# Experts' scores turned once, spread over the partitions by DMA and multiplied on turned tokens, with unread matrix products up to the router

## The chip, the cores and the metric

The kernel runs on one core of a Trainium2 chip. The metric is device time in microseconds (us) of one execution; lower is better. Engines are called PE (TensorE), DVE (VectorE), ACT (ScalarE), POOL (GpSimd) and SP (SyncE, which only issues DMAs here).

## The reference

Two transformer layers on 1,024 tokens of 128 numbers: x = x + block(layernorm(x)) six times. The last three blocks, in order, are self-attention with 16 heads, a depooling block (product with W_in, a bias and depooled context rows), and a mixture of 8 experts with 512 tokens each. The change lies behind the attention:

```python
x = x + _L1_xattn_ref(_layernorm(x, axis=-1), ctx_2048, mask_BxS2_if0, ...)
x = x + _L1_ffn_ref(_layernorm(x, axis=-1), wg, w1, w3, w2)

scores = jax.nn.softmax(xt @ wg, axis=-1)
top_scores, sel = jax.lax.top_k(scores.T, CAPACITY)
token_idx = sel.reshape(-1)
routed = xt[token_idx] * top_scores.reshape(-1, 1)
h = jax.nn.silu(jnp.einsum('ecd,edh->ech', routed, w1)) * jnp.einsum('ecd,edh->ech', routed, w3)
routed_out = jnp.einsum('ech,ehd->ecd', h, w2).reshape(-1, dim)
out = jnp.zeros_like(xt).at[token_idx].add(routed_out)
```

## The kernel before

Tokens lie in 8 tiles (NT) of 128; a half `b` is 4 tiles (TB), or 512 tokens. `y` holds the normalised tokens, tokens in partitions; `yT` holds them turned, features in partitions. Each engine has one hand-written stream of instructions, in which semaphores wait; the order of the work is the order of that code.

**Between attention and experts.** DVE makes the statistics and rows `y` of norm 4 and norm 5 (L1270, L1275, L1287) with ACT's square roots (L898); PE turns `y` (`transpose_y`, L385), ACT copies the turned half to `yT` (L889). For norm 4 PE adds bias (L742), depooled rows (L744) and `yT` times `win` (L750) in banks 2 and 3, and DVE adds them to `x` (`add_psum`, L1385). For norm 5 PE makes the router's logits (L759); DVE and ACT make the softmax `sc8` from them (`s_ready`, L1629).

**Experts.** The kernel computes all 1,024 tokens for each expert and masks at the end. The hidden layer of expert `e` is four units `g = 4e + u` (128 of 256 hidden rows, one half of the tokens); a unit is two products of 128x512 (w1 and w3), which ACT passes through Silu (L1146) and DVE multiplies (L1637). Expert 0 uses unscaled tokens (`unscaled`, L769): PE spreads its scores over the partitions (`spread_scores`, L777), ACT copies them, DVE scales the products (`scaled_unit`, L1645 and L1646), and POOL makes the last product of its four units (`first_product`, L1246). For experts 1 to 7, POOL scales `y` by the expert's scores (`scaled_tokens`, L1237), PE turns the result in bank 0, one half ahead of the units u = 1 and u = 2 of the expert before (`turn_ys`, L786), ACT copies it to `ysT` (two slots), and `hidden` (L801) multiplies it. Between the units stand eight rounds of a threshold search: DVE compares (L1669), PE counts (`count`, L826), DVE narrows (L1680 to L1684). `FREED` and `UNITS` fix where the rounds lie; from round 2 a round is four units and one count. The down products (L817) come at the end, with DVE adding them to `x` (L1655).

SP's last DMAs ahead of the output are the experts' weights (L368 to L370). `keep_busy(n)` (its matmul at L392) issues n bf16 products of 128x512 that nothing reads; it is used ahead of and in the attention.

Of the kernel before, what the change touches and what calls it, by code (L numbers as in the profile page):

```python
# [15 lines left out]
ALU = mybir.AluOpType  # L16
AX = mybir.AxisListType
F32 = mybir.dt.float32
# [3 lines left out]
P = 128  # L22
# [91 lines left out]
def build(nc, x_in, ctx_in, ctxkT_in, xmask_in, lens_in, wqkv0_in, wqk0_in, wo0_in, rf_in, bias0_in, clips_in,  # L114
          wgu_in, wd_in, wqkv1_in, gamma_in, beta_in, win_in, bin_in, gres_in, ginit_in,
          wg_in, w1_in, w3_in, w2_in, const_in, jbits_in, out, parts_dram):
    with ExitStack() as ctx:
# [10 lines left out]
        def cst(name, rows=P):  # L128
# [127 lines left out]
        smask = sb("smask", [P, NT, NE])  # L256
        ys = big[:, 0:2 * NT * P].rearrange("p (k t d) -> p k t d", k=2, t=NT)
        ysT = big[:, 2 * NT * P:4 * NT * P].rearrange("p (k n) -> p k n", k=2)
# [12 lines left out]
            "proj_psum turns_ready frac_ready fabs_ready feat_ready kv_psum kv_ready kvT_psum kvT_ready qo_psum oTs_ready qkvo_psum o_ready oT_psum oT_ready wo_psum "  # L271
            "x0_ready vx_ready sx_psum sx_read nmx_ready lx_ready px_ready pxT_psum pxT_ready ox_psum oxs_ready oxt_psum ox_used x1_ready "
            "clip_exp wq_ready wT_psum wT_ready wdrow_psum wdrow_ready wdb_psum "
# [3 lines left out]
            "scores_psum tw_ready shifted_pool shifted_dve shifted_act oT1_ready o_psum t_psum p_ready pv_done wdb_used out1_ready lno_var lno_std x3_ready "  # L277
            "len_ready cs_psum zeros_ready ends_ready same_ready times_ready step_ready cum_psum csq_ready upd_ready dep_psum dep_ready onehot_ready e_psum "
            "x4_ready lg_psum lgm_ready lge_ready s_ready ge_ready cnt8_psum a0_ready ab0_read h0_ready "
            "eq_ready rank_psum smask_ready ys_ready ysT_psum ysT_ready ab_psum silu_ready h_ready "  # L280
            "w2_psum acc_done out_done").split()}

        experts_in = sem("experts_in")
        heads0_rest = sem("heads0_rest")
        heads_loaded = [sem(f"heads_loaded{b}") for b in range(B)]
# [33 lines left out]
        def _(sp):  # L319
# [58 lines left out]
        def _(pe):  # L378
# [346 lines left out]
            for n in range(2 * NPAIR):  # L725
# [14 lines left out]
            for b in range(B):  # L740

                pe.matmul(bank[2 + b], lhsT=cst("ones", 1), rhs=bin_row, start=True, stop=False)  # L742
                for t in range(TB * b, TB * b + TB):
                    pe.matmul(bank[2 + b][:, (t % TB) * D:(t % TB + 1) * D], lhsT=onehot[:, b, (t % TB) * P:(t % TB + 1) * P],  # L744
                              rhs=depool[:, b, :], start=False, stop=False)
            for b in range(B):
                transpose_y(4, (b,))
# [32 lines left out]

            def turn_ys(e, b):

                pe.wait_ge(s["ys_ready"], e)
                pe.wait_ge(s["ysT_ready"], 2 * e + b)
                for t in range(TB * b, TB * b + TB):
                    last = pe.transpose(bank[0][:, (t % TB) * P:(t % TB + 1) * P], ys[:, e % 2, t, :], ident)  # L786
                last.then_inc(s["ysT_psum"], 1)
# [70 lines left out]
            turn_ys(1, 0)  # L858
            for w in range(2):
                unscaled(3, w)  # L860
            turn_ys(1, 1)
            g = 4
# [16 lines left out]
        def _(act):  # L879
# [241 lines left out]
            act.activation(lg[:, :, :], lg[:, :, :], ACT.Exp).then_inc(s["lge_ready"], 1)  # L1121
            def copy_ysT(e, b):
                act.wait_ge(s["ysT_psum"], 2 * e + b + 1)
                copy(ysT[:, e % 2, b * S:(b + 1) * S], bank[0]).then_inc(s["ysT_ready"], 1)

            act.activation(unread[:, 6:8], clips[:, :], ACT.Silu)
# [3 lines left out]
            for g in range(4):  # L1130
                if g in (1, 2):
                    copy_ysT(1, g - 1)
                act.wait_ge(s["a0_ready"], g + 1)
                act.activation(sg[:, g, :], sg[:, g, :], ACT.Silu).then_inc(s["silu_ready"], 1)
            for g in range(4, 4 * NE):
                e, u = divmod(g, 4)
                if u in (1, 2) and e + 1 < NE:
                    if e == 1:
                        act.wait_ge(s["ab0_read"], 4)
                    copy_ysT(e + 1, u - 1)  # L1140
# [9 lines left out]
        def _(pool):  # L1150
# [15 lines left out]
            pool.wait_ge(y_ready, NT)  # L1166
            pool.memset(vext0[:, :, :, :], 0.0).then_inc(s["zeros_ready"], 1)
            pool.wait_ge(loaded["ctx"], 64)
# [9 lines left out]
            pool.wait_ge(s["v_ready"], NT)  # L1178
            pool.wait_ge(s["zeros_ready"], 1)
            k_sc = fscale[:, :, H16:2 * H16]  # L1180
# [68 lines left out]
            scaled_tokens(1)  # L1249
            first_product(0)  # L1250
            scaled_tokens(2)
            for g in range(1, 4):
                first_product(g)
            for e in range(3, NE):
                scaled_tokens(e)
# [3 lines left out]
        def _(dve):  # L1259
# [123 lines left out]
            def add_psum(b, first_bank, done, step=1):  # L1383
                xs = x[:, TB * b:TB * (b + 1), :]
                dve.tensor_tensor(xs, xs, bank[first_bank + step * b].rearrange("p (t d) -> p t d", t=TB), ALU.add).then_inc(done, 1)  # L1385
            dve.wait_ge(s["wo_psum"], 1)
            add_psum(0, 1, s["x0_ready"], 4)
            dve.wait_ge(s["x0_ready"], 1)
            norm_stats(0)
# [3 lines left out]
            dve.wait_ge(s["wo_psum"], 2)  # L1393
            add_psum(1, 1, s["x0_ready"], 4)
            dve.wait_ge(s["x0_ready"], 2)
            dve.wait_ge(s["wdb_psum"], 1)
# [6 lines left out]
            def x_out(t):  # L1403
# [3 lines left out]
                dve.tensor_tensor(tmp[:, t, :].rearrange("p (h d) -> p h d", h=HX), o[:, :, 0:DX],  # L1407
                                  xrec[:, :].unsqueeze(2).to_broadcast([P, HX, DX]), ALU.mult).then_inc(s["ox_used"], 1)
                dve.wait_ge(s["ox_used"], t + 1)
                dve.tensor_tensor(x[:, t, :], x[:, t, :], tmp[:, t, :], ALU.add).then_inc(s["x1_ready"], 1)  # L1410
                dve.wait_ge(s["x1_ready"], t + 1)
                link(dve.bn_stats(stats[:, t, :], x[:, t, :]))
# [353 lines left out]
```

## Time and profile before

| | us |
|---|---|
| median of 3 runs | 390.33 |
| lowest, highest | 388.24, 393.52 |
| the profiled execution, whole | 389.45 |
| its span, first to last instruction | 387.6 |
| PE busy | 343.1 (88%) |
| DVE, ACT, POOL busy | 284.5, 212.4, 112.8 |

A row of busy time counts an engine as busy also while a product runs at half clock. The chain of waits is followed back from the last instruction, so what stands in it set the end. The router starts about 284 us into the span, the hidden layers of experts 1 to 7 run from 298 to 355 us, the down products until 384 us.

### The profile page before, as it was taken

The numbers are of one execution on the slowest core, as the hardware profiler recorded it, in microseconds if no ns is written. First come the engines' busy times: TensorE is split into PE (matmuls) and PEld (weight loads), VectorE is DVE, ScalarE is ACT, GpSimd is POOL, SyncE is SP. The second block draws the span as 40 slices with busy tenths as digits, with TensorE's granted clock in tenths as the row PEclk, the third lists the DMA queues.
The fourth block names the chain that finished last, engine by engine and source line by source line (L and its number), as shares of the span: only waits on it lengthen the run. The fifth ranks groups of instructions, "written<-read, shape, count | busy, mean of one in ns | idle before, by whom it ended". The sixth has DMA issues, their size and how long they took to land.

```text
span 387.6 us, 6848 instructions
## 1 busy us (share of the span) xinstructions
PE 343.1 (88%) x2384; PEld 212.9 (55%) x2384; DVE 284.5 (73%) x833; ACT 212.4 (55%) x388; POOL 112.8 (29%) x133
## 2 busy tenths in 40 slices
PE   8979977687166978999999999998799999999995
PEld 3523434464023434667667667764556455556995
DVE  5699788497788847878878889966847456655664
ACT  2877724666454627877877877874245343442000
POOL 5520000432047107544544545530016523000000
PEclk9989999999665989999999999999569999999999
DMA  7300000000000045699000000000000000000001
GB/s 239 102 1 3 0 0 2 0 3 2 0 0 0 14 130 103 149 134 286 5 2 3 3 2 0 3 3 2 1 0 0 2 0 0 2 0 2 1 2 54
DMA packets 11360, 12.12 MB, mean 31 GB/s; under 512 B 1812, under 2 KB 9983, under 8 KB 11135
## 3 DMA queue, kind: packets, MB, share of 16 engines
q1 hardware_dynamic: 10735, 11.30, 12.0%
q10 hardware_dynamic: 592, 0.40, 0.4%
q8 instruction: 19, 0.31, 0.4%
q14 instruction: 14, 0.11, 0.1%
HBM read 9.59 MB, written 2.10 MB: 30 GB/s over the span
## 4 chain that ended last, share of the span: by engine, by line
PE 71%; DVE 20%; ACT 6%; issue 3%; POOL 1%; DVEq 0%; ACTq 0%
PE psum L696 15%; PE psum L801 12%; PE psum L817 7%; PE psum L711 7%; PE psum L686 4%; PE psum L769 2%; PE psum L429 2%; DVE y L1287 2%; PE psum L440 2%; PE psum L459 2%; DVE stats L1270 2%; PE psum L396 2%; DVE ring L1566 2%; PE psum L786 2%; PE psum L639 1%
## 5 line engine op out<-in xcount | busy, mean ns | idle before, releaser
L1566 DVE CUSTOM_DVE_ANT_0 ring<-psum,const 128x512 f32<-128x512 f32 x128 | 80.5, 686 | 17.6 <-PE psum L686 17.6
L1093 ACT ACTIVATE big<-psum 128x512 f32<-128x512 f32 x128 | 69.4, 600 | 13.6 <-PE psum L696 11.8
L1230 POOL TENSOR_SCALAR ring<-ring,tmax 128x512 f32<-128x512 f32 x80 | 55.3, 697 | 55.1 <-DVE tmax L1566 55.0
L696 PE MATMUL psum<-const,ring 128*128 128x128 f32 x512 | 66.0, 278 | 0.0
L696 PEld LDWEIGHTS psum<-const,ring 128*128 128x128 f32 x512 | 54.7, 140 | 14.0 <-issue 6.3
L801 PE MATMUL psum<-big,arena 128*128 128x512 f32 x112 | 50.9, 594 | 0.1
L1146 ACT ACTIVATE sg<-psum 128x512 f32<-128x512 f32 x28 | 16.7, 597 | 31.3 <-PE psum L801 31.2
L889 ACT ACTIVATE big<-psum 128x512 f32<-128x512 f32 (+3 forms) x34 | 21.8, 643 | 22.0 <-PE psum L543 7.6
L711 PE MATMUL psum<-big,vpad 128*32 128x256 f32 x512 | 30.9, 382 | 0.5 <-ACT big L1093 0.5
L801 PEld LDWEIGHTS psum<-big,arena 128*128 128x128 f32 x112 | 19.9, 190 | 20.2 <-issue 20.2
L1187 POOL TENSOR_TENSOR big<-big,nmx 128x616 f32<-128x616 f32 x8 | 9.7, 1216 | 61.0 <-DVE nmx L1427 61.0
L1237 POOL TENSOR_TENSOR big<-y,sc 128x1024 f32<-128x1024 f32 x7 | 13.3, 1913 | 47.7 <-DVE tmp L1669 30.0
L1655 DVE SCALAR_TENSOR_TENSOR x<-psum,smask,x 128x128 f32<-128x128 f32 x64 | 18.0, 344 | 10.3 <-PE psum L817 10.3
L1085 ACT ACTIVATE ring<-ring,tmax 128x512 f32<-128x512 f32 x32 | 23.1, 723 | 0.3 <-DVE tmax L1566 0.3
L686 PE MATMUL psum<-big 48*128 48x512 bf16 x128 | 20.4, 384 | 1.6 <-DVE tmax L1566 1.0
L817 PE MATMUL psum<-w,big 128*128 128x128 f32 x192 | 21.7, 275 | 0.0
L817 PEld LDWEIGHTS psum<-w,big 128*128 128x128 f32 x192 | 21.5, 192 | 0.0
L711 PEld LDWEIGHTS psum<-big,vpad 128*32 128x32 f32 x512 | 15.0, 109 | 11.5 <-ACT big L1093 3.3
L889 ACT ACTIVATE yT<-psum 128x512 f32<-128x512 f32 x12 | 7.2, 597 | 18.1 <-PE psum L385 14.4
L1680 DVE SCALAR_TENSOR_TENSOR tmp<-psum,tmp 128x128 f32<-128x128 f32 x7 | 2.0, 292 | 20.3 <-PE psum L826 20.3
L1637 DVE TENSOR_TENSOR big<-psum,sg 128x512 f32<-128x512 f32 x20 | 13.4, 686 | 1.9 <-ACT sg L1146 1.8
L543 PE MATMUL psum<-const,big 128*77 128x128 f32 x64 | 8.8, 280 | 6.4 <-ACT big L991 6.4
(265 smaller groups left out, 589.7 us busy)
## 6 DMA issues: line engine op xcount, KB each, us to landing
arena<-in_w SPq DMA_DIRECT2D x2, 1024.0 KB, 12.3
qk_parts<-arena SPq DMA_DIRECT2D x12, 128.0 KB, 2.1
big<-qk_parts SPq DMA_DIRECT2D x8, 128.0 KB
big<-qk_parts SPq DMA_DIRECT2D x8, 96.0 KB
x<-in_x SPq DMA_DIRECT2D x2, 256.0 KB, 3.7
big<-qk_parts SPq DMA_DIRECT2D x8, 64.0 KB
out_x<-x SPq DMA_DIRECT2D x2, 256.0 KB, 2.3
const<-in_const SPq DMA_DIRECT2D x1, 486.5 KB
```

The costliest lines, as they stand in the source:

```text
L686: pe.matmul(bank[i % 4 + a], lhsT=heads[rows, b, 0, hp, q * P:(q + 1) * P], rhs=heads[rows, b, 1, hp, :], start=True, stop=True).then_inc( ...
L696: last = pe.transpose(bank[4 + i % 3][:, k * P:(k + 1) * P], tw[:, i % 8, k * P:(k + 1) * P], ident)
L711: last = pe.matmul(sums_bank(pair)[at:at + 32, 0:2 * P], lhsT=vpad[:, b * TB + k, 2 * hp + a, :], rhs=pT[:, pair % 2, a, k, :].rearrange(" ...
L801: last = pe.matmul(bank[2 + 2 * (g % 3) + w], lhsT=ww[:, e, c * P:(c + 1) * P], rhs=ysT[:, e % 2, b * S:(b + 1) * S], start=True, stop=True)
L817: last = pe.matmul(bank[2 * (e % 4) + b][:, (t % TB) * D:(t % TB + 1) * D], lhsT=hmoe[e][:, c, t * P:(t + 1) * P], rhs=w2[:, e, c, :], sta ...
L889: return act.activation(o, i, ACT.Copy)
L1085: act.activation(tw[:, i % 8, :], tw[:, i % 8, :], ACT.Identity, scale=-1.0, bias=tmax[:, i % 8:i % 8 + 1]).then_inc(s["shifted_act"], 1)
L1093: act.activation(pT[:, pair % 2, i % 2, :, (j // 2) * P:(j // 2 + 1) * P], bank[4 + i % 3].rearrange("p (k n) -> p k n", k=4), ACT.Exp, sc ...
L1146: act.activation(sg[:, u, :], bank[2 + 2 * (g % 3)], ACT.Silu).then_inc(s["silu_ready"], 1)
L1230: pool.tensor_scalar(tw[:, i % 8, :], tw[:, i % 8, :], -1.0, tmax[:, i % 8:i % 8 + 1], ALU.mult, ALU.add).then_inc(s["shifted_pool"], 1)
L1566: dve.tensor_tensor_reduce(out=tw[:, i % 8, :], in0=bank[i % 4], in1=cst("dist")[:, at:at + S], scale=1.0, scalar=-3.0e38, op0=ALU.mult, o ...
L1655: ins = dve.scalar_tensor_tensor(x[:, t, :], bank[2 * (e % 4) + b][:, (t % TB) * D:(t % TB + 1) * D], smask[:, t, e:e + 1], x[:, t, :], AL ...
```

## The change

1. PE turns the scores of all experts once (`turn_scores`, 64x128, bank 7), ACT copies them to `scT`, SP stores `scT` in DRAM and, for each expert 1 to 7, loads its eight rows of 128 scores into all 128 partitions of `spread` (512 KB, one buffer). POOL multiplies `yT` by `spread` straight into `ysT`. The turns on PE (14 times 4) and the copies on ACT (14) are gone. A load is issued when POOL has used `spread` for the expert before; POOL writes a slot when the units of expert e-2 are done.
2. POOL's order: `scaled_tokens(1)`, four `first_product`, `scaled_tokens(2)` and on; before, expert 2's scaling stood behind the first `first_product`.
3. Behind the last turn of attention and up to the router PE gets 28 unread products (`keep_busy`), and bias, depooled rows and input products of the two halves are interleaved.
4. Some semaphores are merged (`x0_ready`, `x1_ready`, `zeros_ready`), with as many waits in place, but `ox_used` is now signalled one DVE addition later.

```diff
+            sp.wait_ge(s["scT_ready"], 1)
+            sp.dma_start(rows_dram.rearrange("t e n -> (t e) n"), scT[:, :]).then_inc(rows_moved, 16)
+            sp.wait_ge(rows_moved, 16)
+            for e in range(1, NE):
+                if e >= 2:
+                    sp.wait_ge(s["tokens_ready"], e - 1)
+                sp.dma_start(spread[:, :].rearrange("p (t n) -> p t n", t=NT),
+                             rows_dram[:, e, :].rearrange("(a t) n -> a t n", a=1).to_broadcast([P, NT, P])).then_inc(rows_moved, 16)
...
             values(NPAIR - 1)
+            keep_busy(2)
             turn_out(NPAIR - 1)
...
+            add_bias(0)
+            keep_busy(5)
+            add_depooled(0)
+            keep_busy(5)
+            transpose_y(4, (0,))
+            add_bias(1)
+            add_input(0)
+            add_depooled(1)
+            transpose_y(4, (1,))
+            keep_busy(4)
+            add_input(1)
+            keep_busy(3)
...
+            def turn_scores():
+
+                pe.transpose(bank[7][0:NE * NT, 0:P], sc8[:, :, :].rearrange("p t e -> p (t e)"), ident).then_inc(s["scT_psum"], 1)
...
-                if 1 <= u <= 2 and e + 1 < NE:
-                    turn_ys(e + 1, u - 1)
-                pe.wait_ge(s["ysT_ready"], 2 * e + b + 1)
+                pe.wait_ge(s["tokens_ready"], e)
...
             transpose_y(5, (0,))
+            keep_busy(3)
             pe.wait_ge(yT_ready, YT0[5] + 1)
             logits(0)
+            keep_busy(6)
             transpose_y(5, (1,))
...
             pe.wait_ge(s["s_ready"], 1)
+            turn_scores()
             for b in range(B):
                 spread_scores(b)
+            pe.wait_ge(s["scT_ready"], 1)
...
+            act.wait_ge(s["scT_psum"], 1)
+            copy(scT[:, :], bank[7][0:NE * NT, 0:P]).then_inc(s["scT_ready"], 1)
...
-                if e >= 3:
-                    pool.wait_ge(s["ysT_psum"], 2 * (e - 1))
-                pool.tensor_tensor(ys[:, e % 2, :, :], y[:, :, :], sc8[:, :, e:e + 1].to_broadcast([P, NT, D]),
-                                   ALU.mult).then_inc(s["ys_ready"], 1)
+                pool.wait_ge(rows_moved, 16 * (e + 1))
+                if e == 2:
+                    pool.wait_ge(s["ab0_read"], 4)
+                elif e >= 3:
+                    pool.wait_ge(s["ab_psum"], 4 * (e - 1))
+                pool.tensor_tensor(ysT[:, e % 2, :], yT[:, :], spread[:, :], ALU.mult).then_inc(s["tokens_ready"], 1)
```

PE's order between attention and router, before (L720 turns the last attention output, L742 bias, L744 depooled rows, L385 turns y, L750 input, L759 logits):

```order
L720 MATMUL psum<-const,sg 128x128 x2
L742 MATMUL psum<-sg,const 128x512
L744 MATMUL psum<-depool,onehot 128x128 x4
L742 MATMUL psum<-sg,const 128x512
L744 MATMUL psum<-depool,onehot 128x128 x4
L385 MATMUL psum<-const,y 128x128 x4
L750 MATMUL psum<-win,yT 128x128 x4
L385 MATMUL psum<-const,y 128x128 x4
L750 MATMUL psum<-win,yT 128x128 x4
L385 MATMUL psum<-const,y 128x128 x4
L759 MATMUL psum<-wg,yT 128x8 x4
```

The same place now (L402 is an unread product, L753 bias, L758 depooled rows, L395 turns y, L765 input); the four L402 to its end are followed by input, three L402, a turn, three L402, logits and six L402:

```order
L730 MATMUL psum<-const,sg 128x128 x2
L753 MATMUL psum<-sg,const 128x512
L402 MATMUL psum<-wguT,ident_bf 128x512 x5
L758 MATMUL psum<-depool,onehot 128x128 x4
L402 MATMUL psum<-wguT,ident_bf 128x512 x5
L395 MATMUL psum<-const,y 128x128 x4
L753 MATMUL psum<-sg,const 128x512
L765 MATMUL psum<-win,yT 128x128 x4
L758 MATMUL psum<-depool,onehot 128x128 x4
L395 MATMUL psum<-const,y 128x128 x4
L402 MATMUL psum<-wguT,ident_bf 128x512 x4
```

Half 1's bias and depooled rows moved behind the turn of half 0, and unread products stand in the gaps.

PE's order from the softmax on, before (L777 spreads expert 0's scores, L769 unscaled units, L826 a count, L786 turns of scaled tokens, L801 hidden units):

```order
L777 MATMUL psum<-const,sc 128x128 x8
L769 MATMUL psum<-yT,arena 128x512 x2
L826 MATMUL psum<-tmp,all_bf 128x128 x8
L786 MATMUL psum<-const,big 128x128 x4
L769 MATMUL psum<-yT,arena 128x512 x2
L786 MATMUL psum<-const,big 128x128 x4
L801 MATMUL psum<-big,arena 128x512 x2
L786 MATMUL psum<-const,big 128x128 x4
```

And now (L811 turns all scores, L805 spreads, L797 unscaled units, L848 a count, L823 hidden units):

```order
L811 MATMUL psum<-const,sc 64x128
L805 MATMUL psum<-const,sc 128x128 x8
L797 MATMUL psum<-yT,arena 128x512 x2
L848 MATMUL psum<-tmp,all_bf 128x128 x8
L797 MATMUL psum<-yT,arena 128x512 x2
L823 MATMUL psum<-big,arena 128x512 x6
L848 MATMUL psum<-tmp,all_bf 128x128 x8
```

Nothing of expert 1's preparation is left on PE; its first unit stands straight behind the unscaled ones.

POOL's order there now (L1255 scales tokens, L1263 is `first_product`); the six rows of L1255 were one behind the first `first_product` and five behind the last:

```order
L1245 TENSOR_SCALAR ring<-ring,tmax 128x512 x80
L1255 TENSOR_TENSOR big<-yT,big 128x1024
L1263 TENSOR_TENSOR big<-big,sg 128x512 x4
L1255 TENSOR_TENSOR big<-yT,big 128x1024 x6
```

Expert 2's scaling moved behind all four first products.

## Rows read from the trace of the kernel before

**Rows 1.** The page: chain by engine; TensorE's granted clock in 40 slices of 9.7 us.

```profile
PE 71%; DVE 20%; ACT 6%; issue 3%; POOL 1%; DVEq 0%; ACTq 0%
PEclk9989999999665989999999999999569999999999
```

**Rows 2.** Chain of waits, in time: start us, us, engine, tile, line, instructions.

```profile
286.43 4.92 PE psum L769 x6
291.35 1.78 PE psum L777 x16
...
297.46 0.44 PE psum L786 x4
297.90 1.72 PE psum L801 x4
...
303.93 0.45 PE psum L826 x8
...
306.15 0.08 issue
306.23 1.95 PE psum L801 x4
...
344.02 6.87 PE psum L801 x16
```

**Rows 3.** Stretches: from:to, length; busy PE, PEld, DVE, ACT, POOL; clock, DMA share, GB/s.

```profile
270.30:280.60 10.30, 8.06 (x32) 5.96 (x30) 9.26 (x41) 2.16 (x5) 0.00 (x0) 0.50 0.00 1
284.00:290.80 6.80, 6.80 (x16) 3.78 (x15) 2.39 (x7) 3.32 (x5) 1.33 (x1) 0.50 0.00 0
```

**Rows 4.** Timeline, two places: start, us, engine, line, operation [idle before].

```profile
134.76 1.89 PE L392 MATMUL psum<-wguT,ident_bf 128*128 128x512 bf16 x8
...
277.26 2.08 PE L750 MATMUL psum<-win,yT 128*128 128x128 f32 x8 [0.69 <-ACT yT L889]
279.57 0.68 DVE L1385 TENSOR_TENSOR x<-x,psum 128x512 f32<-128x512 f32 x1
280.88 1.06 PE L759 MATMUL psum<-wg,yT 128*128 128x8 f32 x8 [0.69 <-ACT yT L889]
284.72 1.71 PE L759 MATMUL psum<-wg,yT 128*128 128x8 f32 x8
287.26 1.28 ACT L1126 ACT_TABLE_LOAD   x1
287.77 0.23 DVE L1629 TENSOR_TENSOR sc<-lg,smx 128x64 f32<-128x64 f32 x1
311.81 1.29 DVE L1637 TENSOR_TENSOR big<-psum,sg 128x512 f32<-128x512 f32 x2
```

**Rows 5.** DMA issues: tile, queue, count, KB each, median us from issue to landing.

```profile
qk_parts<-arena SPq DMA_DIRECT2D x12, 128.0 KB, 2.1
x<-in_x SPq DMA_DIRECT2D x2, 256.0 KB, 3.7
out_x<-x SPq DMA_DIRECT2D x2, 256.0 KB, 2.3
wgu<-in_wgu SPq DMA_DIRECT2D x1, 384.0 KB, 5.0
```

**Rows 6.** Groups by line and shape: count | busy us, mean ns | idle before.

```profile
L1237 POOL TENSOR_TENSOR big<-y,sc 128x1024 f32<-128x1024 f32 x7 | 13.3, 1913 | 47.7 <-DVE tmp L1669 30.0 <-PE psum L786 17.7
L1246 POOL TENSOR_TENSOR big<-big,sg 128x512 f32<-128x512 f32 x4 | 6.1, 1540 | 3.1 <-ACT sg L1134 3.1
L1218 POOL TENSOR_TENSOR x<-x,beta 128x512 f32<-128x512 f32 x2 | 2.5, 1274 | 5.1 <-DVE y L1287 5.1
...
L889 ACT ACTIVATE yT<-psum 128x512 f32<-128x512 f32 x12 | 7.2, 597 | 18.1 <-PE psum L385 14.4
```

**Rows 7.** Stretches in which PE waited and then lost its clock, columns as rows 3.

```profile
20.00:24.60 4.60, 2.63 (x5) 0.89 (x6) 4.60 (x8) 2.67 (x5) 1.61 (x1) 1.00 0.00 0
24.60:28.00 3.40, 3.24 (x6) 0.63 (x6) 3.40 (x9) 2.58 (x5) 0.00 (x0) 0.50 0.01 2
```

More of the change, by code:

```diff
@@ L115, in build @@
           wgu_in, wd_in, wqkv1_in, gamma_in, beta_in, win_in, bin_in, gres_in, ginit_in,
-          wg_in, w1_in, w3_in, w2_in, const_in, jbits_in, out, parts_dram):
+          wg_in, w1_in, w3_in, w2_in, const_in, jbits_in, out, parts_dram, rows_dram):
     with ExitStack() as ctx:
@@ L256, in build @@
         smask = sb("smask", [P, NT, NE])
-        ys = big[:, 0:2 * NT * P].rearrange("p (k t d) -> p k t d", k=2, t=NT)
+        spread = big[:, 0:NT * P]
+        scT = sb("scT", [NE * NT, P])
         ysT = big[:, 2 * NT * P:4 * NT * P].rearrange("p (k n) -> p k n", k=2)
@@ L271, in build @@
             "proj_psum turns_ready frac_ready fabs_ready feat_ready kv_psum kv_ready kvT_psum kvT_ready qo_psum oTs_ready qkvo_psum o_ready oT_psum oT_ready wo_psum "
-            "x0_ready vx_ready sx_psum sx_read nmx_ready lx_ready px_ready pxT_psum pxT_ready ox_psum oxs_ready oxt_psum ox_used x1_ready "
+            "vx_ready sx_psum sx_read nmx_ready lx_ready px_ready pxT_psum pxT_ready ox_psum oxs_ready oxt_psum ox_used "
             "clip_exp wq_ready wT_psum wT_ready wdrow_psum wdrow_ready wdb_psum "
@@ L277, in build @@
             "scores_psum tw_ready shifted_pool shifted_dve shifted_act oT1_ready o_psum t_psum p_ready pv_done wdb_used out1_ready lno_var lno_std x3_ready "
-            "len_ready cs_psum zeros_ready ends_ready same_ready times_ready step_ready cum_psum csq_ready upd_ready dep_psum dep_ready onehot_ready e_psum "
+            "len_ready cs_psum ends_ready same_ready times_ready step_ready cum_psum csq_ready upd_ready dep_psum dep_ready onehot_ready e_psum "
             "x4_ready lg_psum lgm_ready lge_ready s_ready ge_ready cnt8_psum a0_ready ab0_read h0_ready "
-            "eq_ready rank_psum smask_ready ys_ready ysT_psum ysT_ready ab_psum silu_ready h_ready "
+            "eq_ready rank_psum smask_ready scT_psum scT_ready tokens_ready ysT_psum ysT_ready ab_psum silu_ready h_ready "
             "w2_psum acc_done out_done").split()}
         experts_in = sem("experts_in")
+        rows_moved = sem("rows_moved")
         heads0_rest = sem("heads0_rest")
@@ L739, in _, with add_bias, add_depooled @@
             pe.wait_ge(s["tw_ready"], NPSTEP * NPAIR)
-            for b in range(B):
+            def add_bias(b):
                 pe.matmul(bank[2 + b], lhsT=cst("ones", 1), rhs=bin_row, start=True, stop=False)
+            def add_depooled(b):
                 for t in range(TB * b, TB * b + TB):
@@ L745, in _, with add_input @@
                               rhs=depool[:, b, :], start=False, stop=False)
-            for b in range(B):
-                transpose_y(4, (b,))
+            def add_input(b):
                 pe.wait_ge(yT_ready, YT0[4] + b + 1)
@@ L779, in spread_scores @@
                 last.then_inc(s["ysT_psum"], 1)
[L781 to L787, printed above, removed]
+            def turn_scores():
+                pe.transpose(bank[7][0:NE * NT, 0:P], sc8[:, :, :].rearrange("p t e -> p (t e)"), ident).then_inc(s["scT_psum"], 1)
             def hidden(g):
@@ L1121, in _ @@
             act.activation(lg[:, :, :], lg[:, :, :], ACT.Exp).then_inc(s["lge_ready"], 1)
-            def copy_ysT(e, b):
-                act.wait_ge(s["ysT_psum"], 2 * e + b + 1)
-                copy(ysT[:, e % 2, b * S:(b + 1) * S], bank[0]).then_inc(s["ysT_ready"], 1)
+            act.wait_ge(s["scT_psum"], 1)
+            copy(scT[:, :], bank[7][0:NE * NT, 0:P]).then_inc(s["scT_ready"], 1)
             act.activation(unread[:, 6:8], clips[:, :], ACT.Silu)
@@ L1136, in _ @@
                 e, u = divmod(g, 4)
[L1137 to L1140, printed above, removed]
                 act.wait_ge(s["ab_psum"], g + 1)
@@ L1166, in _ @@
             pool.wait_ge(y_ready, NT)
-            pool.memset(vext0[:, :, :, :], 0.0).then_inc(s["zeros_ready"], 1)
+            link(pool.memset(vext0[:, :, :, :], 0.0))
             pool.wait_ge(loaded["ctx"], 64)
@@ L1178, in _ @@
             pool.wait_ge(s["v_ready"], NT)
-            pool.wait_ge(s["zeros_ready"], 1)
             k_sc = fscale[:, :, H16:2 * H16]
@@ L1249, in _ @@
             scaled_tokens(1)
-            first_product(0)
-            scaled_tokens(2)
-            for g in range(1, 4):
+            for g in range(4):
                 first_product(g)
-            for e in range(3, NE):
+            for e in range(2, NE):
                 scaled_tokens(e)
@@ L1384, in add_psum @@
                 xs = x[:, TB * b:TB * (b + 1), :]
-                dve.tensor_tensor(xs, xs, bank[first_bank + step * b].rearrange("p (t d) -> p t d", t=TB), ALU.add).then_inc(done, 1)
+                ins = dve.tensor_tensor(xs, xs, bank[first_bank + step * b].rearrange("p (t d) -> p t d", t=TB), ALU.add)
+                if done is None:
+                    link(ins)
+                else:
+                    ins.then_inc(done, 1)
             dve.wait_ge(s["wo_psum"], 1)
-            add_psum(0, 1, s["x0_ready"], 4)
-            dve.wait_ge(s["x0_ready"], 1)
+            add_psum(0, 1, None, 4)
             norm_stats(0)
@@ L1393, in _ @@
             dve.wait_ge(s["wo_psum"], 2)
-            add_psum(1, 1, s["x0_ready"], 4)
-            dve.wait_ge(s["x0_ready"], 2)
+            add_psum(1, 1, None, 4)
             dve.wait_ge(s["wdb_psum"], 1)
@@ L1407, in x_out @@
                 dve.tensor_tensor(tmp[:, t, :].rearrange("p (h d) -> p h d", h=HX), o[:, :, 0:DX],
-                                  xrec[:, :].unsqueeze(2).to_broadcast([P, HX, DX]), ALU.mult).then_inc(s["ox_used"], 1)
+                                  xrec[:, :].unsqueeze(2).to_broadcast([P, HX, DX]), ALU.mult).then_inc(s["dve_chain"], 1)
+                links[0] += 1
+                dve.wait_ge(s["dve_chain"], links[0])
+                dve.tensor_tensor(x[:, t, :], x[:, t, :], tmp[:, t, :], ALU.add).then_inc(s["ox_used"], 1)
                 dve.wait_ge(s["ox_used"], t + 1)
-                dve.tensor_tensor(x[:, t, :], x[:, t, :], tmp[:, t, :], ALU.add).then_inc(s["x1_ready"], 1)
-                dve.wait_ge(s["x1_ready"], t + 1)
                 link(dve.bn_stats(stats[:, t, :], x[:, t, :]))
@@ L1761 @@
     parts = nc.dram_tensor("qk_parts", (B, 2, 2, 3, DH8, HP, S), BF16, kind="Internal").ap()
-    build(nc, *args, res, parts)
+    score_rows = nc.dram_tensor("score_rows", (NT, NE, P), F32, kind="Internal").ap()
+    build(nc, *args, res, parts, score_rows)
     r = run_bass_kernel_spmd(nc, [arrays], core_ids=[0])
```

4 lines of the change are left out of this document (removed).

## The prediction, made before the changed kernel ran

> **What bounds the kernel now.** I read the chain of waits first: its share by engine says where the end was set, PE 71% and DVE 20% of the span [rows 1]. Then the granted clock on the page: it falls in slices 29 and 30, which are the stretch between attention and router [rows 1]. The busy time by stretch dates that: half clock (1.2 GHz) from 270.3 to 280.6 us and again from 284.0 to 290.8 [rows 3]. Then the timeline, to see who waits for whom there.
>
> Up to 282 us the chain is DVE's: it makes statistics and rows `y` one after the other, and PE only has to deliver in time. The tightest place is the second input product: PE L750 begins at 277.26 and takes 2.08 for two halves' rows of work, to 279.34, and DVE's addition that needs it begins at 279.57 [rows 4], when DVE has finished the rows ahead of it. So a faster PE gains nothing there, but a later one costs at once.
>
> From the router on PE never stops: six instructions of L769 (three products) at half clock take 4.92 us, then L777, then turns (0.44 us a half) and units (1.72 us) without a gap to the end [rows 2]. In that part every us taken from PE is a us of the kernel, as long as nobody else becomes late.
>
> **What is removed from PE.** Expert turns: 14 halves of 0.44 us, 6.2 us in all. Two of them stand ahead of expert 1's first unit, which begins at 297.90, two between it and expert 2's, which begins at 306.23, and ten behind that [rows 2]. ACT loses 14 copies; ACT only waits there, so that is worth nothing.
>
> **What the unread products bring.** 28 products of 512 columns. Eight such took 1.89 us at full clock, the last one's way through included [rows 4]; I count 0.21 to 0.24 each, 6 us in all. They stand in gaps in which PE waits for DVE's rows or ACT's copies (PE is busy 8.06 of 10.3 us there even at half clock [rows 3]), so they are hidden if the clock is full; if it is half, each costs double and so does all around it (rival A). What they can give is the clock. In the first low stretch the path is DVE's, so it gives 0. In the second, logits of the second half would take 1.06 as those of the first half did at full clock, not 1.71 [rows 4], and the product ahead of them, partly in the low stretch, saves some 0.3 more; the scores are there 0.9 us earlier, at 288.0 - 0.9 = 287.1 (L1629 ends at 288.0 [rows 4]). PE ended the logits at 286.43 [rows 2], now at 285.5. Three products L769 then take 3 x 0.86 = 2.6 us, to 288.1, where they took until 291.35 [rows 2]. I take it that the clock holds; the attempt that it doesn't is a rival.
>
> **What the new path to expert 1 costs.** Turn of the scores behind these products: 288.1 + 0.1. ACT's copy of 64x128: 0.3 by estimate (128x512 take 0.60 [rows 6]), with the hand-over 0.4, so `scT` is there at 288.6; the table load of 1.28 us (L1126 [rows 4]) now comes behind it, ends near 290.1, and delays expert 0's score copies to there; DVE's scaling still starts 2 us earlier than before and the unscaled units are ready on PE at 288.2 + 1.8 (L777 [rows 2]) + two units of 1.72 + one count of 0.45 = 293.9.
> Store of 32 KB, not in the trace: the nearest row is 128 KB in 2.1 us, which with 256 KB in 2.3 leaves little that depends on size; the bounds are 1.5 and 2.3 [rows 5]. I take 2.0: landed at 290.7.
> Load of 512 KB in rows of 512 bytes: two loads of 256 KB side by side, same row size, land after 3.7; 384 KB in a crowd of others land after 5.0; from 128 and 256 KB (2.1 and 2.3) one would go on to 2.7 [rows 5]. I take 3.7, bounds 2.7 and 5.0. Landed at 294.5. The Trainium skill, "DMA: Bandwidth & Descriptors", the table of the two cost components, would have about 2.0 us fixed and the bytes over 436 GB/s; by that estimate the load takes 3.2 us and the sum is 0.5 us lower.
> POOL's product of 128x1024: before it took 1.91, with the score constant along a row. Both inputs now run along the row, as in L1218 and L1246, which need 1.27 and 1.54 for 512 [rows 6]. So 2.55, bounds 1.9 and 3.1. Ready at 297.05.
> So expert 1 starts at 297.1 and not at 297.9, and PE stands still from 293.9 to 297.1, 3.2 us. What is late next is expert 1's units, and with them count 1.
>
> **What the stall does to the clock.** In this trace PE was busy 2.63 of 4.6 us, then ran at half clock for 3.4 us, in which dense products brought the clock back [rows 7]. The new stall is longer. I expect the same fall: 3.4 us at half clock lose 1.7 us. The Trainium skill, "TensorE: Matmul & The Clock Gate", section "HAM oscillation — how this bites in real kernels", says just this of a PE that waits for a DMA between bursts: the next burst starts cold. By the rule the 1.7 us are due; without it they are not.
>
> **Expert 2.** Its scaling now stands behind four first products: 297.1 + 4 x 1.54 + 2.55 = 305.8. Its load (297.1 + 3.8) lies under these. PE, at full clock, would be through with expert 1 at 297.1 + 4 x 1.72 + 0.45 = 304.4, with the fallen clock at 306.1. So either POOL or the clock sets expert 2's start at 305.8 to 306.1, against 306.23 before [rows 2]: the two losses cover each other, and up to here the change has gained 0.1 to 0.4. I take 0.1.
>
> **Experts 3 to 7.** PE needs 4 x 1.72 + 0.45 = 7.3 us an expert. The loop of load, wait (0.1) and POOL takes 3.7 + 0.1 + 2.55 = 6.35, so it runs ahead and PE is the bound. Saved: 10 turns, 4.4 us. Given back: a unit needs DVE's product made behind the narrowing; where no turn stood between (round 1) PE waited 0.08 us, 306.15 [rows 2], since DVE's first of two products (311.81 + 0.69 [rows 4]) ends 1.7 us behind the count and PE comes back after 1.72. Six rounds now look like that: 0.5 us. Net 3.9.
>
> **Merged semaphores**: as many waits as before; `ox_used` comes one addition later, and PE is two tiles behind it: 0.
>
> **Sum.** 389.45 (the profiled execution) - 0.1 - 3.9 = 385.4 us. The median of the runs shown is 0.9 us above that execution; I forecast by the profiled one. Against the median it is 1.3% less. About 2% is what a measurement can tell from no change here.
>
> **Rivals.**
> (A) The clock falls ahead of the router anyway, that is, the unread products don't do their work. For it: PE has to wait for `y` at five places whatever is put between, the bias product uses a single row, and the clock fell at 270.3. Against: twelve more full products before that. If 284 to 290.8 stays at half clock, `scT` is ready at 291.4 + 0.4 = 291.8 and not 288.6: 3.2 us later, 388.6; the stall then is about the same. If the fall is earlier, the fillers themselves run at 0.43 us each and make the second input product, with 0.2 us to spare, about 3 us late: 388.4. Whole stretch at half clock: some 7 us, 392.5. Chance 0.18.
> (B) The other side: the loop of load and POOL becomes the bound. Both at their upper ends: 5.0 + 0.1 + 3.2 = 8.3 an expert. Expert 1 starts at 299.1, expert 2 at 299.1 + 6.1 + 3.2 = 308.4, expert 7 at 308.4 + 5 x 8.3 = 349.9. Before it started at 344.02 + 2 x 1.72 = 347.5 [rows 2], so the kernel ends at 389.45 + 2.4 = 391.9, slower. It decides from a loop of 7.4 us on; it costs up to 5 us an extra us a loop. For it: one buffer, strictly in turn, and all 128 partitions read the same eight rows, which no row here shows at this size. Against: 1 us of margin. Chance 0.13.
> (C) Quick path: store 1.5, load 2.7, POOL 1.9, no lasting fall of the clock. Expert 1 starts at 294.9, expert 2 at 294.9 + 6.1 + 1.9 = 302.9, 3.3 earlier: 389.45 - 3.3 - 3.9 = 382.2. Part of it gives 383.5. Chance 0.17.
> (D) As forecast, 384 to 387: chance 0.47. Something else: 0.05.
>
> **Range and chances.** The forecast's own range is 384 to 387; with most of A and C and the mild part of B 382.8 to 389.5. Faster by over 2% means under 382.5, the far end of C: 0.10. Slower by over 2% means over 398, only A and B together or an unseen wait: 0.03. The rest, 0.87, within.
>
> **What would show it.** Clock 1.0 in the slices up to the router; scores ready near 287; no turns in the expert rounds; PE idle some 3 us ahead of expert 1's first unit, released by POOL; half clock for some 3 us behind it; expert 2's start near 306 with POOL as releaser or no wait at all; rounds of 7.4 us and not 8.2; POOL's product 2.5 us and the load 3.7. The forecast is wrong if rounds are longer than 7.4 (B), if the router starts later than 284 (A), or if the stall is under 1 us (C).

## The result, and the profile after

| | before | changed |
|---|---|---|
| median, us | 391.54 | 413.14 |
| profiled span, us | 387.6 | 410.2 |

The changed kernel is slower: ratio 1.057, interval 1.047 to 1.067. The forecast was 385.4 with a range to 389.5. A few executions in the runs below took longer for a reason that no trace shows (one of run 7 took 831.19 us); the ratios leave these out, and the profile of run 2 is of one of them (419.01 us).

The page of the changed kernel: the DMA issues (as rows 5), the chain by engine and the clock (as rows 1).

```profile
PEclk9999999897568999999999999989959899898999
...
PE 55%; DVE 17%; issue 10%; DMA 9%; ACT 5%; POOL 3%; POOLq 1%; DVEq 0%; ACTq 0%
...
big<-score_rows SPq DMA_DIRECT2D x7, 512.0 KB, 8.6
```

PE's share of the chain went from 71% to 55%, and DMA, absent in [rows 1], has 9%. A load of 512 KB lands after 8.6 us. Slice 28 (276.9 to 287.1 us), in which the router's logits stand, is at full clock; slice 27 is not (PE has half clock from some 272.4 to 275.7 us), and behind the router the clock dips in slices 30, 32, 35 and 37.

Chain of waits of the changed kernel from the scores' turn on (as rows 2; start, us, what):

```profile
287.15 0.12 PE psum L811
...
287.29 0.28 ACT scT L913
...
287.59 3.34 DMA score_rows<-scT
...
290.95 8.83 DMA big<-score_rows
...
299.94 2.35 POOL big L1255
302.29 0.02 issue
302.31 8.50 DMA big<-score_rows
```

Store 3.34, load 8.83, POOL 2.35, load 8.50: that is the path, and PE stands beside it. The row of the groups for the units, and POOL's row (as rows 6):

```profile
L823 PE MATMUL psum<-big,arena 128*128 128x512 f32 x112 | 59.4, 671 | 23.0 <-POOL big L1255 22.6
...
L1255 POOL TENSOR_TENSOR big<-yT,big 128x1024 f32<-128x1024 f32 x7 | 16.5, 2359 | 88.5 <-DMA big<-score_rows 88.5
```

PE waits 22.6 us for POOL, and POOL waits 88.5 us for the loads (41.7 of it ahead of the first). The starts of POOL's seven products, in the timeline:

```profile
299.94 2.34 POOL L1255 TENSOR_TENSOR big<-yT,big 128x1024 f32<-128x1024 f32 x1 [41.66 <-DMA big<-score_rows]
302.24 4.93 POOL L1263 TENSOR_TENSOR big<-big,sg 128x512 f32<-128x512 f32 x4
310.88 2.37 POOL L1255 TENSOR_TENSOR big<-yT,big 128x1024 f32<-128x1024 f32 x1 [3.71 <-DMA big<-score_rows]
321.42 2.35 POOL L1255 TENSOR_TENSOR big<-yT,big 128x1024 f32<-128x1024 f32 x1 [8.17 <-DMA big<-score_rows]
...
365.82 2.39 POOL L1255 TENSOR_TENSOR big<-yT,big 128x1024 f32<-128x1024 f32 x1 [8.28 <-DMA big<-score_rows]
```

From expert 2 to expert 7 it is (365.82 - 310.88) / 5 = 11.0 us an expert: load 8.6 + POOL 2.4. PE needs 7.3. Expert 7 starts at 368.2 where it started at 347.5 in the kernel before; that is 20.8 us of the 22.6 us by which the span grew, though attention ended 1.2 us earlier in this trace. The other 1.8 us are expert 7's first two units, 5.20 us behind the wait in place of 2 x 1.72.

The DMA's rate inside the first load and inside a later one (stretches, columns as rows 3, the last two are the DMA engines' share and GB/s):

```profile
297.00:298.00 1.00, 0.00 (x0) 0.00 (x0) 0.00 (x0) 0.00 (x0) 0.00 (x0) 0.50 1.04 59
...
325.50:326.00 0.50, 0.50 (x2) 0.31 (x1) 0.00 (x0) 0.00 (x0) 0.00 (x0) 0.50 0.27 81
...
328.50:329.00 0.50, 0.50 (x4) 0.17 (x3) 0.00 (x0) 0.00 (x0) 0.00 (x0) 1.00 0.26 81
```

59 GB/s with the engines counted as busy all the time, 81 GB/s with 26%: the rate does not follow their busy share, so this share does not say what the limit is. That, and what the rest of the change is worth, is the question for the experiments.

### The profile page after: what moved, and what is told of

The parts are those of the page before. It is cut to its first block, busy times and chain, and to the rows that moved or that the text cites. A ratio compares the mean times of both kernels' runs of the same rounds, so it can differ in the third digit from the quotient of the medians.

```text
span 410.2 us, 6775 instructions
## 1 busy us (share of the span) xinstructions
PE 343.2 (84%) x2352; PEld 208.0 (51%) x2357; DVE 288.5 (70%) x833; ACT 205.0 (50%) x375; POOL 114.6 (28%) x133
## 4 chain that ended last, share of the span: by engine, by line
PE 55%; DVE 17%; issue 10%; DMA 9%; ACT 5%; POOL 3%; POOLq 1%; DVEq 0%; ACTq 0%
PE psum L706 14%; DMA big<-score_rows 9%; PE psum L839 7%; PE psum L721 7%; PE psum L696 4%; POOL big L1255 2%; PE psum L823 2%; PE psum L402 2%; PE psum L439 2%; PE psum L450 2%; PE psum L469 2%; PE psum L395 2%; DVE ring L1584 2%; PE psum L406 1%; PE psum L421 1%
## 5 line engine op out<-in xcount | busy, mean ns | idle before, releaser
L823 PE MATMUL psum<-big,arena 128*128 128x512 f32 x112 | 59.4, 671 | 23.0 <-POOL big L1255 22.6
L823 PEld LDWEIGHTS psum<-big,arena 128*128 128x128 f32 x112 | 22.3, 214 | 54.7 <-POOL big L1255 28.4
L1255 POOL TENSOR_TENSOR big<-yT,big 128x1024 f32<-128x1024 f32 x7 | 16.5, 2359 | 88.5 <-DMA big<-score_rows 88.5
L839 PEld LDWEIGHTS psum<-w,big 128*128 128x128 f32 x192 | 21.5, 192 | 0.0
L913 ACT ACTIVATE big<-psum 77x1024 f32<-77x1024 f32 (+3 forms) x20 | 13.3, 672 | 15.3 <-PE psum L553 8.5
L402 PE MATMUL psum<-wguT,ident_bf 128*128 128x512 bf16 x65 | 18.2, 410 | 2.7 <-DVE mv L1290 2.4
```

Source lines behind the costliest of these rows:

```text
L402: pe.matmul(bank[at], lhsT=ident_bf[:, :], rhs=wguT[:, 0:512], start=True, stop=True)
L823: last = pe.matmul(bank[2 + 2 * (g % 3) + w], lhsT=ww[:, e, c * P:(c + 1) * P], rhs=ysT[:, e % 2, b * S:(b + 1) * S], start=True, stop=True)
L839: last = pe.matmul(bank[2 * (e % 4) + b][:, (t % TB) * D:(t % TB + 1) * D], lhsT=hmoe[e][:, c, t * P:(t + 1) * P], rhs=w2[:, e, c, :], sta ...
L913: return act.activation(o, i, ACT.Copy)
L1255: pool.tensor_tensor(ysT[:, e % 2, :], yT[:, :], spread[:, :], ALU.mult).then_inc(s["tokens_ready"], 1)
```

## Experiments

Times are medians, with the ratio to the kernel before on the same chip; runs 5 and 6 are single executions without an interval. The chips differ a little (the kernel before took 389.4 to 391.5), so two runs from different chips are best compared by what each has over the kernel before. Part 2 of the change (POOL's order) and part 4 (the semaphores) were not run by themselves.

**1. The unread products alone.** The kernel before with part 3 of the change only.

```diff
             values(NPAIR - 1)
+            keep_busy(2)
             turn_out(NPAIR - 1)
...
+            add_bias(0)
+            keep_busy(5)
+            add_depooled(0)
+            keep_busy(5)
```

> The kernel before with only the unread products and the interleaved order up to the router; experts as before. Theory (the router part of the change is good, the experts part costs it all): the clock stays at 2.4 GHz until the softmax, PE reaches the spreading of expert 0's scores 3.0 us earlier relative to the end of attention (287.1 - 262.3 in the changed kernel against 291.35 - 263.5), nothing behind it is taken from PE, so 3.0 us less than before: about 388.5 against the median of 391.5, ratio 0.992. Rival (the unread products push DVE's chain back): no gain or a loss of 1 to 3 us, and the second addition from PSUM is released by PE.

386.22 us, ratio 0.990 (0.985 to 0.995). The kernel before took 389.5 on this chip, so it is 3.3 us less where 3.0 were expected (the 388.5 started from another chip's 391.5). The row that answers to "286.43 4.92 PE psum L769 x6" [rows 2], and the one behind it:

```profile
284.14 2.68 PE psum L787 x6
286.82 1.78 PE psum L795 x16
```

Three products take 2.68 us, at full clock, in place of 4.92, and the spreading starts 3.0 us earlier when both are counted from ACT's L1100 and L1080 at the end of attention. This part is good, and DVE's chain is not held up: its last rows `y` begin 18.7 us behind that ACT instruction (280.68 - 262.00), as in the kernel before (282.15 - 263.48).

**2. The changed kernel without them.**

```diff
             values(NPAIR - 1)
-            keep_busy(2)
             turn_out(NPAIR - 1)
...
-            add_bias(0)
-            keep_busy(5)
```

> The changed kernel without the unread products and with the old order up to the router; experts by DMA. Theory (loop of load and POOL is the whole loss): the scores' turn comes 3 us later and all that follows moves with it, so 3 us over the changed kernel, about 416; the loads take 8.6 us and a loop 11 us as there. Rival (the unread products are part of the loss): less than 413.

416.75 us, ratio 1.064 (1.057 to 1.072), 3.6 us over the changed kernel by the medians, about the 3 expected; the intervals of the two overlap, so the size is not shown. The loop stays (loads 9.0 us, 11.4 us an expert in this trace). With run 1, which gains, it says that the loss is in the experts.

**3. The same loads from different addresses.**

```diff
                 sp.dma_start(spread[:, :].rearrange("p (t n) -> p t n", t=NT),
-                             rows_dram[:, e, :].rearrange("(a t) n -> a t n", a=1).to_broadcast([P, NT, P])).then_inc(rows_moved, 16)
+                             w1_in.rearrange("e d h -> d e h")[:, :, 0:P]).then_inc(rows_moved, 16)
```

> The changed kernel, but each load reads 128 x 8 different rows of 512 bytes, out of the weights w1, in place of the eight rows of scores that all partitions share (the scaling of experts 1 to 7 is thereby by other numbers). Same destination, same number and size of pieces, same queue and waits. Theory H (all partitions reading the same eight rows slows the load): the load falls from 8.6 to about 3.7 us, the loop to 3.7 + 2.4 = 6.2 us, under PE's 7.4, and the time to about 388. Theory Q (1,024 pieces of 512 bytes from one queue cost 8 us wherever they lie): load 8.6 us, time 413.

389.56 us, ratio 1.000 (0.997 to 1.003). The DMA issues of this run:

```profile
big<-in_w SPq DMA_DIRECT2D x7, 512.0 KB, 3.7
score_rows<-scT SPq DMA_DIRECT2D x1, 32.0 KB, 3.6
```

3.7 us, the number that the prediction took for a load. The number of pieces, the queue and the destination are not the cause; the source is. Some 21.5 us hang on it (the changed kernel had 21.6 us over the kernel before on its chip, this one 0.1).

**4. An expert's scores as one row of 4 KB.**

```diff
-            sp.dma_start(rows_dram.rearrange("t e n -> (t e) n"), scT[:, :]).then_inc(rows_moved, 16)
+            sp.dma_start(rows_dram.rearrange("e t n -> (e t) n"), scT[:, :]).then_inc(rows_moved, 16)
...
-                sp.dma_start(spread[:, :].rearrange("p (t n) -> p t n", t=NT),
-                             rows_dram[:, e, :].rearrange("(a t) n -> a t n", a=1).to_broadcast([P, NT, P])).then_inc(rows_moved, 16)
+                sp.dma_start(spread[:, :],
+                             rows_dram[e].rearrange("(a t) n -> a (t n)", a=1).to_broadcast([P, NT * P])).then_inc(rows_moved, 16)
```

> The changed kernel with the scores stored expert by expert, so that an expert's eight rows are one row of 4 KB, loaded whole into each partition: 128 pieces of 4 KB instead of 1,024 of 512 bytes (one more DVE operation of 0.23 us orders the scores). The source is still shared by all partitions. Theory H in its form by bytes (one place of DRAM read 128 times gives some 60 to 85 GB/s): load 6 to 9 us, time above 405. Theory H in its form by place (rows 4 KB apart fall on one channel or bank) and theory Q: load 3 to 4 us, time about 388.

389.8 us, ratio 1.000 (0.997 to 1.002), load 3.5 us. So 128 readers of one place are not slow in themselves. (The scores of all experts are also turned in another order here; the store took 3.6 us as in run 3.)

**5. Rows side by side, again in pieces of 512 bytes.**

```diff
-        spread = big[:, 0:NT * P]
+        spread = big[:, 0:NT * 160].rearrange("p (t n) -> p t n", t=NT)
```

> As the run with rows of 4 KB (scores stored expert by expert), but loaded in 1,024 pieces of 512 bytes again, since the rows in SBUF stand 640 bytes apart. The source is shared by all partitions and eight rows lie next to each other in DRAM; in the changed kernel they lay 4 KB apart. Theory P (the pitch of 4 KB in DRAM slows the shared load): 3.5 to 4 us as with 4 KB pieces, time about 389. Theory S (many small reads of the same place are slow, wherever the rows lie): about 8.6 us, time about 413.

389.15 us, load 3.7 us. Theory S falls; what is left is the distance of the rows.

**6. Only the distance changed.**

```diff
-    score_rows = nc.dram_tensor("score_rows", (NT, NE, P), F32, kind="Internal").ap()
+    score_rows = nc.dram_tensor("score_rows", (NT, NE, P + 16), F32, kind="Internal").ap()
```

> The changed kernel with every row of scores in DRAM 576 bytes long (512 used), so that an expert's eight rows lie 4,608 bytes apart in place of 4,096; same 1,024 pieces of 512 bytes, same shared source, same layout otherwise. Theory P (the pitch of exactly 4 KB is what slows it): load about 3.7 us, time about 389. Rival N (the rows have to lie next to each other, in few KB, to be read fast): load 8 us or more, time about 413.

390.24 us (389.51 for the kernel before). The DMA issues:

```profile
big<-score_rows SPq DMA_DIRECT2D x7, 512.0 KB, 4.0
```

64 bytes behind each row, 4,608 bytes between an expert's rows in place of 4,096, and the load falls from 8.6 (8.1 to 9.0 for the seven) to 4.0 us (3.7 to 4.1). Theory P holds. Run 3, whose rows differ from partition to partition, is fast though a partition's eight rows lie 128 KB apart; so it seems to take both, one set of rows read by all partitions and 4,096 bytes between them. Different rows at just 4,096 bytes were not tried, and what in the memory makes it so is not shown.

**7. Two buffers, source as in the changed kernel.**

```diff
                 if e >= 2:
-                    sp.wait_ge(s["tokens_ready"], e - 1)
+                    sp.wait_ge(s["tokens_ready"], e - 2)
```

(From expert 3 on; the odd experts have their own buffer and semaphore.)

> The changed kernel with two buffers for the spread scores, so that a load is issued while POOL still works on the expert before; source and pieces as in the changed kernel. Theory L (the loop load, POOL, load is the whole bound of that stage): it shrinks from 11.0 to the load alone, 8.6 us, if the loads behind one another don't slow each other; six steps by 2.4 us less, 413 - 14 = 399. If two loads in flight overlap their fixed parts, down to 7.7 a step, 393. Rival (the load's rate depends on what runs beside it): the load grows beyond 9 us and the time stays over 404.

394.09 us, ratio 1.014 (1.009 to 1.018): the faster of the two cases expected. The loads still take long (8.8 us in the median, up to 12.2 with two under way),

```profile
big<-score_rows SPq DMA_DIRECT2D x7, 512.0 KB, 8.8
```

but each is now issued one expert earlier, and POOL's products from expert 3 on follow PE:

```profile
321.55 2.39 POOL L1255 TENSOR_TENSOR big<-yT,big 128x1024 f32<-128x1024 f32 x1 [5.38 <-PE psum L823]
329.24 2.39 POOL L1255 TENSOR_TENSOR big<-yT,big 128x1024 f32<-128x1024 f32 x1 [5.30 <-PE psum L823]
```

329.24 - 321.55 = 7.69 us an expert, not 11.0. So there are two cures, a quick load or a second buffer; 4.3 us remain over run 4, and the first load, which nothing hides, is 5.7 us longer (9.14 against 3.44 in the two chains).

**8. The stall ahead of expert 1 filled.** Run 4 with sixteen unread products.

```diff
             for w in range(2):
                 unscaled(3, w)
+            keep_busy(16, 0)
             g = 4
```

> The kernel with rows of 4 KB (389.8 us), with 16 more unread products on PE ahead of expert 1's first unit, 3.4 us where PE waits for POOL. Theory (the wait drops the clock, and expert 1's first three units take 8.33 us instead of 5.15): the clock stays at 2.4 GHz, the three units take 5.2 us. What that is worth: up to 3.2 us, 386.6, if PE sets what follows; POOL has expert 2 ready only at 306.0, against 303.5 for PE then, so rather 1 to 1.5 us, about 388.5. Rival (the clock falls whatever is done, or its fall is hidden wholly by POOL): 389.8.

387.23 us, ratio 0.994 (0.991 to 0.997), against 389.8 without them. Expert 1's first three units, in the chain of run 4 and in the timeline of this run:

```profile
298.35 8.33 PE psum L824 x12
```

```profile
294.29 3.62 PE L403 MATMUL psum<-wguT,ident_bf 128*128 128x512 bf16 x16
...
298.69 5.42 PE L824 MATMUL psum<-big,arena 128*128 128x512 f32 x12 [0.79 <-POOL big L1257]
```

8.33 became 5.42 (three units at full clock are 3 x 1.72 = 5.2). The same stretches (columns as rows 3, the granted clock ahead of the last two), of run 4,

```profile
298.40:300.40 2.00, 2.00 (x3) 0.97 (x4) 0.44 (x1) 0.00 (x0) 2.00 (x2) 0.50 0.48 186
300.40:302.40 2.00, 2.00 (x4) 0.82 (x3) 0.00 (x0) 0.24 (x1) 2.00 (x3) 0.50 0.20 76
302.40:304.40 2.00, 2.00 (x4) 0.71 (x3) 0.69 (x1) 0.36 (x1) 2.00 (x3) 0.54 0.00 0
```

and of this one:

```profile
298.40:300.40 2.00, 1.71 (x4) 0.87 (x5) 0.79 (x1) 0.00 (x0) 2.00 (x3) 1.00 0.21 86
300.40:302.40 2.00, 2.00 (x6) 0.93 (x5) 0.69 (x1) 0.60 (x1) 2.00 (x2) 1.00 0.43 176
```

Half clock (1.2 GHz) for some 6 us behind the stall in the one, full clock (2.4 GHz) in the other. The gain is 2.6 us and not the 1.3 expected, because in run 4 PE is late at expert 2 and not POOL: in its timeline the first unit of expert 2 comes at 306.96 + 1.72 = 308.7, while POOL had it ready at 303.60 + 2.36 = 306.0. In this run both come to 306.1 to 306.3.

**9. POOL's product in two halves.**

```diff
-                pool.tensor_tensor(ysT[:, e % 2, :], yT[:, :], spread[:, :], ALU.mult).then_inc(s["tokens_ready"], 1)
+                pool.tensor_tensor(ysT[:, e % 2, 0:S], yT[:, 0:S], spread[:, 0:S], ALU.mult)
+                pool.tensor_tensor(ysT[:, e % 2, S:], yT[:, S:], spread[:, S:], ALU.mult).then_inc(s["tokens_ready"], 1)
```

> The kernel with rows of 4 KB (389.8 us), with POOL's product of 128x1024 made in two halves of 128x512. Theory B (DVE's comparison, which has two inputs in SBUF, stands until the running POOL instruction ends: 2.66 us where it takes 0.68 alone): no comparison over some 1.9 us, the one at 310 us shorter by about 1.2, and the time 0.5 to 1 us less. Rival (DVE is slowed for another reason, or waits for the whole pair): comparisons of 2.6 us remain, time 389.8 or a little more.

389.88 us, ratio 1.000 (0.997 to 1.003): no time gained, where 0.5 to 1 us was expected. In run 4 PE waits 0.26 us behind the comparison that is held up, so there was little to gain. The mechanism is there, though. The timeline of run 4 (POOL's product for expert 3, DVE's comparisons of a count),

```profile
309.70 2.36 POOL L1256 TENSOR_TENSOR big<-yT,big 128x1024 f32<-128x1024 f32 x1 [3.75 <-DMA big<-score_rows]
309.95 2.66 DVE L1689 TENSOR_TENSOR tmp<-sc,tmp 128x512 bf16<-128x512 f32 x1
```

and of this one:

```profile
308.93 1.30 POOL L1256 TENSOR_TENSOR big<-yT,big 128x512 f32<-128x512 f32 x1 [3.71 <-DMA big<-score_rows]
308.96 1.82 DVE L1690 TENSOR_TENSOR tmp<-sc,tmp 128x512 bf16<-128x512 f32 x1
310.15 1.78 POOL L1257 TENSOR_TENSOR big<-yT,big 128x512 f32<-128x512 f32 x1
```

In both, DVE's comparison ends 0.5 to 0.6 us behind POOL's instruction (2.66 and 1.82 us, 0.68 alone; the longest is 0.84 us shorter, 1.2 was expected), and in the second POOL's second half is the one that waits (1.78 us in place of 1.30).

**10 and 11. A kernel that beats both.** Rows of 4 KB; expert 1's tokens scaled, turned and copied as before; loads from expert 2 on, each issued when the buffer is free. In run 11 also DVE's order of work in a round.

```diff
-            for e in range(1, NE):
-                if e >= 2:
-                    sp.wait_ge(s["tokens_ready"], e - 1)
+            for e in range(2, NE):
+                if e >= 3:
+                    sp.wait_ge(s["tokens_ready"], e - 2)
...
             count(0)
+            turn_ys(0)
             for w in range(2):
                 unscaled(3, w)
+            turn_ys(1)
```

> The changed kernel with rows of 4 KB, and with expert 1's tokens scaled, turned and copied as in the kernel before, so that store and first load lie beside experts 0 and 1; loads from expert 2 on, each issued when the buffer is free. Theory: no stall ahead of expert 1, no fall of the clock there. Against the run with the unread products alone (386.2): 12 turns of 0.44 us less, 0.37 us a round back for the unit that waits for DVE's product (7.69 us a round measured against 4 x 1.72 + 0.45 = 7.33), six rounds: 386.2 - 5.3 + 2.2 = 383.1. Rival (POOL's product with two full inputs blocks DVE's comparison of two SBUF inputs, 2.6 us instead of 0.68, and that stands on the path): 1 to 2 us more, 384 to 385.

382.89 us, ratio 0.985 (0.979 to 0.990), 383.1 expected: as the theory has it.

```diff
-UNITS = ((0, 0, 0), (0, 1, 1)) + ((1, 1, 2),) * 6
+UNITS = ((0, 0, 0), (0, 1, 1)) + ((1, 2, 1),) * 6
```

> The same, and from round 2 on DVE makes two units' products between its second comparison and the narrowing and one behind, instead of one and two (UNITS (1, 2, 1) for (1, 1, 2)), so that the product that PE waits for behind a count is made ahead of it. Theory (the 0.37 us a round is that wait): 2.2 us less than without it, about 381. Rival (the wait is not DVE's product): the same time as without it.

380.95 us, ratio 0.980 (0.976 to 0.984), 381 expected. A round in the chain of run 4, and in that of this run:

```profile
328.15 0.45 PE psum L849 x8
328.60 1.77 PE psum L824 x4
330.37 0.09 issue
330.45 5.39 PE psum L824 x12
335.84 0.45 PE psum L849 x8
```

```profile
313.51 0.45 PE psum L861 x8
313.96 6.92 PE psum L836 x16
320.88 0.45 PE psum L861 x8
```

7.69 us against 7.37: the 0.3 us of waiting for DVE's product is gone. Run 10, which differs from run 11 in this order alone, has five such rounds of 7.69 us, so it is 1.6 of the 1.9 us between their medians. From the start of expert 1's units (295.02) to 375.84 the chain is PE's but for one piece:

```profile
302.39 0.08 issue
```

## Why the prediction was wrong

**The clock at the router: right.** Scores at 286.0 (forecast 287.1, with the end of attention 1.2 us earlier in that run), three products in 2.68, full clock from 276 us on. Ahead of that its sign, "clock 1.0 in the slices up to the router", failed: from some 272.4 to 275.7 us the clock was half, in spite of the unread products. It cost nothing: DVE's last rows `y` began 18.7 us behind the end of attention in both kernels, so the price that rival A put on an early fall was not paid. Run 1 shows the worth, 3.3 us in all.

**The load: the step that failed.** "I take 3.7, bounds 2.7 and 5.0. Landed at 294.5." It took 8.1 to 9.0 us. The rows behind it moved different data for every partition; run 3 gives 3.7 for that case. None of them had 128 partitions reading one set of rows 4,096 bytes apart. The prediction named the shared rows in rival B and let its price end at 5.0, a row that had no shared source at all. So its "runs ahead and PE is the bound" for experts 3 to 7 failed with it. The bound of an operation that no row shows was taken from its size alone. The estimate by the table of the two cost components in "DMA: Bandwidth & Descriptors" of the Trainium skill was 3.2; runs 4 and 5 (3.5 and 3.7) come near it, the changed kernel (8.6) does not, and the measurement decides. The same page, section "Latency and other measured facts", says that copies whose row pitch in HBM is a large power of two slow down, and that 4 KiB more of pitch bring the rate back while 192 bytes more do not. Its rates are for pitches of 512 KiB to 8 MiB; the changed kernel (8.6) against run 6 (4.0) shows the like at 4 KiB, cured by 512 bytes more, with a source that all partitions share.

**The mechanism of rival B: right, its size and chance wrong.** The loop of load and POOL became the bound, from 7.4 us on as said; it was 11.0 and not 8.3 (where the rival also took 3.2 for POOL, above its own bound of 3.1). Its working with the measured sizes: expert 2 ready at 310.88 + 2.37 = 313.25, and 5 x 11.0 on from there expert 7 starts at 368.2, as the trace has it. A chance of 0.13 for it was too low with one buffer, a serial loop and 1 us of margin on an unknown load.

**The store: off.** 3.3 us and not 2.0. In runs 2, 10 and 11 it took 1.8, in the eight other kernels that have it 3.1 to 3.6. Why is open.

**POOL's product: right**, 2.36 us (forecast 2.55).

**What would have come with a load of 3.7.** Run 3 and run 4 are that kernel: 389.6 and 389.8, not 385.4. Three terms were too small. The store, 1.6 us. The fallen clock: expert 1's three units 8.33 us and not 5.15, 3.2 us lost, where 1.7 was forecast; run 8 gets 2.6 of it back. And the unit that waits for DVE: the prediction read 0.08 us at 306.15 [rows 2], but the unit behind it took 1.95 where 1.72 is the rule, so the wait is 0.3. It took such a wait for six rounds; run 4 has four rounds of 7.69 us (7.33 was forecast without it) and one dearer wait, 0.5 us, ahead of them, some 1.9 us where 0.5 was forecast. The row of 1.95 stands in the same group and was not read. Run 11, where that wait is gone, shows it. Together these are 4.5 us; load and POOL's product, each some 0.2 us below the forecast, give 0.4 back. The rule of the Trainium skill, "TensorE: Matmul & The Clock Gate", section "HAM oscillation — how this bites in real kernels", that a burst behind a wait for a DMA starts cold, is borne out by runs 4 and 8: behind 4.20 us of waiting the three units took 8.33 us, with the wait filled 5.42.

**That the two losses cover each other (expert 2): wrong.** Expert 2's first unit came at 308.7 in run 4, not at 306: PE, with three slow units, was behind POOL, so each us of the clock counted.

**The turns: right.** 0.44 us each. In run 10 twelve of them are gone, 5.3 us; five rounds of 7.69 us in place of 7.33 take 1.8 of it back, and run 10 stands 3.3 us below run 1.

## What to carry to other kernels

An operation that the trace does not show has to be bounded by a row that is like it in what it reads, not only in size; where none is, the upper bound is open, and a serial loop that hangs on it (one buffer, transfer, use, transfer) deserves the second buffer or a large chance of loss. If many partitions read the same rows of DRAM, lay these side by side or pad their distance: here 64 bytes a row were worth some 21 us (21.6 us over the kernel before against 0.7). And a helper that holds the clock up is worth about as much in a wait that a change creates (2.6 us, run 8) as in the ones that it found (3.3 us, run 1).

## What was not expected of the hardware

- One DMA of 1,024 pieces of 512 bytes from eight rows shared by all 128 partitions: 8.6 us with 4,096 bytes between the rows (59 to 81 GB/s, with the DMA engines counted as busy between 26% and all of the time), 4.0 with 4,608, 3.7 side by side, 3.5 as one piece of 4 KB a partition.
- A POOL product with its inputs in SBUF holds up a DVE operation with two SBUF inputs until it ends: 2.66 us in place of 0.68. The kernel before has it too, with one of POOL's inputs constant along the row, but the two only touched there: DVE's L1669 at 313.01 took 0.76 us and ended 0.5 us behind POOL. Whichever starts first runs on: in run 9 POOL's second half took 1.78 us in place of 1.30. The Trainium skill, "GPSIMD Engine Reference", section "Specifications", names contention of the two for just this kind of DVE operation; the trace agrees. DVE's products that read PSUM and SBUF kept their 0.68 us beside the same POOL instruction.
- POOL's product of 128x1024 takes 1.91 us with one input constant along the row and 2.36 with both full.
- The store of 32 KB took 1.8 us in some kernels and 3.1 to 3.6 in others, with the same instruction; open.
